# A decoder layer with two expert stages: normalised rows are turned a block later, records go out behind the root, and fc1's bias becomes a column added by Gelu

## The chip, the cores and the metric

The kernel runs on one core of a Trainium2 chip. The time is that of one execution on the device, in microseconds (us). Three executions of the kernel before took 695.67, 696.64 and 699.89 us; their median is 696.64 us.

A core has engines that run side by side and wait for each other by semaphores: TensorE (PE in the profile; PEld is its loading of weights), VectorE (DVE), ScalarE (ACT), GpSimd (POOL) and SyncE (SP). DMA engines, 16 of them, move data. POOL issues all indirect DMAs (gathers and scatters by a list of row numbers), SP most of the plain ones.

## The reference

One layer on x of 4 x 512 rows of 512 numbers:

```python
x = x + attn(layernorm(x))            # gated linear recurrence, three projections and an output projection
x = x + by_class(layernorm(x))        # 4 experts (512x512), one for each token, chosen by its token id
x = x + ffn(layernorm(x))             # 8 experts, the 2 best of each token:
    probs = softmax(x @ gate_w); top-2; shares times alpha[expert]
    h = gelu(x @ fc1_w[e] + fc1_b[e]);  y = h @ fc2_w[e] + fc2_b[e];  out = sum of share * y
```

fc1_b and fc2_b aren't zero. All is float32.

## The kernel before

**Three stages.** The attention stage works on the four sequences. The first expert stage (class experts) works on 19 blocks of 128 rows (`NB2`), the second (top-2 experts) on 39 (`NB3`). A block holds rows of one expert, gathered from DRAM by row number. A matrix product of float32 accuracy is made of three f16 products (`three`, L695 to L697): a high and a low half of the rows, a high and a low half of the weights. 12 matmuls of 512 columns make one product of a block.

**First expert stage, block j.** POOL gathers the rows (`gather2`, L560). TensorE turns them (L860, eight f16 transposes), ScalarE copies them back (L1118), TensorE multiplies (`z2`), ScalarE and VectorE make the hidden rows (L1143, L1572), TensorE turns them (L852), ScalarE and VectorE copy a high and a low half (L1159, L1597), TensorE multiplies again (`out2`), VectorE adds the residual (`x2`, L1587). These rows are scattered to the output by POOL (L576) and normalised for the next stage: VectorE takes statistics, POOL the root and a shift (`root3`, L567 and L569), ScalarE normalises (L1154), SP stores. TensorE turns the normalised rows (`turn_x3`, L852), ScalarE copies them (L1136), and TensorE makes the gate's logits of them (`logits2`, L873). Beside this the second stage's weights are loaded by SP and split into halves, ScalarE L1123 and VectorE L1578, one matrix of 512x512 a block in blocks 2 to 17.

**Records.** Which block and place a token's two choices get is worked out by VectorE in four groups of 5, 4, 5 and 5 blocks of tokens. A record (12 bytes for each of 128 tokens) is scattered by POOL into a table in DRAM (`place`, L594); two for each block of tokens, 38 in all. Groups 0 and 1 are the early ones, and the second stage's first 11 blocks (`EARLY3`) hold only tokens of these. SP reads a block's column of records back (`read_columns`, L452) when all early, or all late, records have landed; POOL's gather of the second stage (`gather3`, L640) waits for a whole group of columns (0 to 4, 5 to 10, 11 to 18, 19 to 38).

**Second expert stage, block j.** TensorE: `z3(j)`, turn the next rows, `out3(j-1)`, turn the hidden rows of j. VectorE scales the first product and adds fc1's bias row (L1806), ScalarE makes Gelu of it (L1177), TensorE turns it, ScalarE and VectorE make the halves (L1184, L1819). VectorE adds fc2's bias row to the second product (L1812) and multiplies by the share (L1815), and POOL adds the rows to the output in DRAM (`add3`, L649), one add after the landing of the one before; there are two buffers of y rows. Bias rows are copied to all 128 partitions by SP: for the first 11 blocks one by one (`early_bias`), then all eight experts (`all_biases`).

**What sets the order.** Each engine runs its own list in program order; the loops over j write the lists out. A wait therefore stops all that stands behind it on its engine.

## Time and profile before

| | us |
|---|---|
| the profiled execution | 697.56 |
| its span, first to last instruction | 695.8 |
| TensorE busy | 600.0 (86%) |
| VectorE busy | 437.5 (63%) |
| ScalarE busy | 298.0 (43%) |
| POOL busy | 245.8 (35%) |

Busy shares are means over stages that differ. The mean granted clock of TensorE is 0.95 of its full speed. A block of a stage begins with the first matmul of its first product; 'block j' in the windows below is cut there. The windows list PE, PEld, DVE, ACT and POOL in this order. Rows give the start and the length of an instruction; an idle time in brackets is that of its engine just before it, with what ended it.

### The profile page before, as it was taken

The numbers are of one execution on the slowest core, as the hardware profiler recorded it, in microseconds if no ns is written. First come the engines' busy times: TensorE is split into PE (matmuls) and PEld (weight loads), VectorE is DVE, ScalarE is ACT, GpSimd is POOL, SyncE is SP. The second block draws the span as 40 slices with busy tenths as digits, with TensorE's granted clock in tenths as the row PEclk, the third lists the DMA queues.
The fourth block names the chain that finished last, engine by engine and source line by source line (L and its number), as shares of the span: only waits on it lengthen the run. The fifth ranks groups of instructions, "written<-read, shape, count | busy, mean of one in ns | idle before, by whom it ended". The sixth has DMA issues, their size and how long they took to land.

```text
span 695.8 us, 10293 instructions
## 1 busy us (share of the span) xinstructions
PE 600.0 (86%) x3071; PEld 381.8 (55%) x3071; DVE 437.5 (63%) x816; ACT 298.0 (43%) x422; POOL 245.8 (35%) x253
## 2 busy tenths in 40 slices
PE   2986998998997999996886889779599999999981
PEld 2764876876876655653443455334255555555540
DVE  6798588787697577686655665444255555555550
ACT  3735666666562366674553542212133322322320
POOL 2011111111013133546737465255334444444421
PEclk9999999999899899998999999999799999999996
DMA  8963654853114747785986359975555444444532
GB/s 302 317 226 121 242 177 179 307 183 123 62 60 151 272 167 268 273 286 160 212 197 179 84 164 143 248 185 93 125 91 91 85 86 84 84 88 91 91 47 30
DMA packets 57067, 110.88 MB, mean 159 GB/s; under 512 B 11960, under 2 KB 12088, under 8 KB 57016
## 3 DMA queue, kind: packets, MB, share of 16 engines
q1 hardware_dynamic: 35416, 60.08, 28.4%
q0 software_dynamic: 14208, 35.46, 23.8%
q10 hardware_dynamic: 7392, 14.68, 5.9%
q8 instruction: 29, 0.48, 0.3%
q14 instruction: 22, 0.18, 0.1%
HBM read 80.59 MB, written 29.62 MB: 158 GB/s over the span
## 4 chain that ended last, share of the span: by engine, by line
PE 45%; DVE 17%; DMA 13%; issue 10%; POOL 6%; ACT 6%; SPq 1%; POOLq 0%; ACTq 0%; DVEq 0%
PE bank L695 13%; PE bank L696 12%; PE bank L697 12%; DMA out_rows<-x_rows,row_of_slot 6%; DMA out_rows<-y_rows,slot_row_of_block 5%; PE bank L852 5%; POOL slots_dram L594 3%; DVE scan_state L1243 3%; DVE scan_state L1246 2%; DVE scan_input L1237 2%; DVE scan_state L1250 2%; DVE scan_input L1234 2%; ACT sigmoid_o L1066 1%; DVE mixed_T L1253 1%; PE bank L755 1%
## 5 line engine op out<-in xcount | busy, mean ns | idle before, releaser
L649 POOL DMA_INDIRECT out_rows<-y_rows,slot_row_of_block x39 | 62.1, 1592 | 131.6 <-DVE y_rows L1815 88.8
L695 PE MATMUL bank<-x_norm_T,attn_w 128*128 128x512 f32 x192 | 76.7, 400 | 7.0 <-ACT g_squared L1074 4.5
L1177 ACT ACTIVATE hidden<-hidden_pre 128x512 f32<-128x512 f32 x39 | 24.6, 630 | 133.0 <-DVE hidden_pre L1806 133.0
L696 PE MATMUL bank<-x_norm_T,attn_w 128*128 128x512 f32 x192 | 75.4, 393 | 0.0
L697 PE MATMUL bank<-x_norm_T,attn_w 128*128 128x512 f32 x192 | 75.3, 392 | 0.0
L695 PE MATMUL bank<-expert_w,hidden_T 128*128 x156 | 59.9, 384 | 2.7 <-DVE hidden_T L1819 2.6
L695 PE MATMUL bank<-expert_w,x_T 128*128 x156 | 60.9, 390 | 1.1 <-DVE x_T L1610 0.8
L696 PE MATMUL bank<-expert_w,x_T 128*128 x156 | 60.6, 389 | 0.0
L697 PE MATMUL bank<-expert_w,x_T 128*128 x156 | 60.2, 386 | 0.0
L696 PE MATMUL bank<-expert_w,hidden_T 128*128 x156 | 59.7, 383 | 0.0
L697 PE MATMUL bank<-expert_w,hidden_T 128*128 x156 | 59.6, 382 | 0.0
L1610 DVE SCALAR_TENSOR_TENSOR x_T<-bank,x_T 128x512 f16<-128x512 f32 x39 | 27.0, 691 | 50.6 <-ACT x_T L1131 50.6
L546 POOL TENSOR_TENSOR ctx_stage<-ctx_stage,g_squared 128x512 f32<-128x512 f32 x12 | 15.9, 1324 | 114.0 <-ACT g_squared L1074 114.0
L1184 ACT ACTIVATE hidden_T<-bank,scales_i 128x512 f16<-128x512 f32 x39 | 26.8, 687 | 57.8 <-PE bank L852 57.8
L852 PE MATMUL bank<-ident,hidden 128*128 128x128 f32 x232 | 36.3, 281 | 14.6 <-ACT hidden L1177 13.4
L594 POOL DMA_INDIRECT slots_dram<-slot_row_of_choice,place_of_choice x38 | 41.2, 1085 | 16.5 <-issue 16.5
L640 POOL DMA_INDIRECT x_rows<-x_rows_dram,slot_row_of_block x39 | 40.3, 1033 | 18.7 <-issue 11.8
L695 PEld LDWEIGHTS bank<-x_norm_T,attn_w 128*128 128x128 f32 x192 | 36.4, 190 | 17.5 <-ACT g_squared L1074 6.9
L852 PEld LDWEIGHTS bank<-ident,hidden 128*128 128x128 f32 x232 | 29.3, 144 | 26.7 <-ACT hidden L1177 15.1
L697 PEld LDWEIGHTS bank<-x_norm_T,attn_w 128*128 128x128 f32 x192 | 36.4, 190 | 7.8
L696 PEld LDWEIGHTS bank<-x_norm_T,attn_w 128*128 128x128 f32 x192 | 36.5, 190 | 7.2
L1806 DVE SCALAR_TENSOR_TENSOR hidden_pre<-bank,undo,fc_bias_rows 128x512 f32<-128x512 f32 x28 | 21.0, 751 | 29.4 <-PE bank L697 28.2
(276 smaller groups left out, 1372.4 us busy)
## 6 DMA issues: line engine op xcount, KB each, us to landing
to_measure<-in_expert_w ACTq DMA_DIRECT2D x14, 1024.0 KB, 6.0
raw<-in_expert_w SPq DMA_DIRECT2D x10, 1024.0 KB, 6.9
x_rows_dram<-x_norm SPq DMA_DIRECT2D x27, 256.0 KB, 2.3
ctx_stage<-in_expert_w SPq DMA_DIRECT2D x6, 1024.0 KB, 6.6
early_bias<-in_fc_b SPq DMA_DIRECT2D x11, 512.0 KB, 5.1
attn_raw<-in_ctxT SPq DMA_DIRECT2D x4, 1024.0 KB, 13.4
x_residual<-in_x SPq DMA_DIRECT2D x16, 256.0 KB, 4.7
x_rows_dram<-x_residual SPq DMA_DIRECT2D x16, 256.0 KB, 4.3
```

The lines of the kernel that those rows point to most:

```text
L594: pool.indirect_dma_start(out=table, out_offset=bass.IndirectOffsetOnAxis(ap=place_i[:, k, t:t + 1], axis=0), in_=vals[:, k, t, :], in_off ...
L640: pool.indirect_dma_start(out=xg[j % 4][:, :], out_offset=None, in_=rows, in_offset=bass.IndirectOffsetOnAxis(ap=cols[:, j, 0:1], axis=0), ...
L649: pool.indirect_dma_start(out=out, out_offset=bass.IndirectOffsetOnAxis(ap=cols[:, j, 1:2], axis=0), in_=yb[:, j % 2, :], in_offset=None, ...
L695: pe.matmul(dst, lhs_lo, rhs[0], start=(n == 0), stop=False)
L696: pe.matmul(dst, lhs_hi, rhs[0], start=False, stop=False)
L697: return pe.matmul(dst, lhs_hi, rhs[1], start=False, stop=last)
L852: last = pe.transpose(dst[:, c * P:(c + 1) * P], src[:, c * P:(c + 1) * P], ident[:, :])
L1177: act.activation(hg[:, :], hb[:, :], ACT.Gelu).then_inc(hg_done, 1)
L1184: act.activation(hgT[:, 0, :], ps_ht[:, :], ACT.Copy, scale=h_scale).then_inc(hgT_hi, 1)
L1243: dve.tensor_tensor_scan(state[:, :], gate[:, :], sig_i[:, :], 0.0, ALU.mult, ALU.add).then_inc(state_done, 1)
L1610: dve.scalar_tensor_tensor(xgT[:, 1, :], ps_xt[:, :], X_SCALE, xgT[:, 0, :], ALU.mult, ALU.subtract).then_inc(xgT_lo, 1)
L1806: dve.scalar_tensor_tensor(hb[:, :], ps_h[:, :], undo[:, 0:1], bias_of(j, 0), ALU.mult, ALU.add).then_inc(hb_done, 1)
```

## The change

In the first expert stage TensorE turns the normalised rows of block j-3 in step j, right after the first product, where it turned those of j-2 at the end of the step; the logits of j-3 come last in the step. ScalarE copies the turned rows after the weights and normalises the rows of j-2 as the last thing of its step. POOL issues a block's records behind the scatter and the root, no longer ahead of them, and they are spread otherwise: 3, 3, 2, 2 for group 0, 3, 4, 1 for group 1, and the last group one step later. In the second stage fc1's bias comes as a column: TensorE turns the raw first product (a plain copy by VectorE), inside the second product of the block before, and ScalarE makes Gelu of the turned product in four pieces of 128 columns, each with its bias column and the scale. SP loads rows of fc2's bias alone, half as long.

```diff
@@ -453,17 +455,14 @@
-                wait(sp, x2_done, (18, 19)[j] if j < 2 else 0)
-                if j == 2:
-                    x3_landed(sp, NB2)
-                    sp.wait_ge(t3_done, NB2)
+                wait(sp, x2_done, (18, 18, 19)[j] if j < 3 else 0)
                 wait(sp, yb_done, j - 2)
                 e = sp.value_load(eb3[0:1, j:j + 1], min_val=0, max_val=E3 - 1)
-                sp.dma_start(bias_e[j % 3][:, :], fc_b[ds(e, 1), :].rearrange("a n -> (a n)").partition_broadcast(P)).then_inc(bias_e_in[j % 3], 16)
+                sp.dma_start(bias_e[j % 3][:, :], fc2_rows[ds(e, 1), :].rearrange("a n -> (a n)").partition_broadcast(P)).then_inc(bias_e_in[j % 3], 16)
...
                 for e in experts:
-                    sp.dma_start(bias[:, e, :], fc_b[e:e + 1, :].rearrange("a n -> (a n)").partition_broadcast(P)).then_inc(bias_in, 16)
+                    sp.dma_start(bias[:, e, :], fc2_rows[e:e + 1, :].rearrange("a n -> (a n)").partition_broadcast(P)).then_inc(bias_in, 16)
@@ -476,8 +475,9 @@
                     read_columns(1)
-                if j >= NB2:
-                    early_bias(j - NB2)
+                if j == NB2:
+                    early_bias(0)
+                    early_bias(1)
@@ -486,8 +486,8 @@
                 early_bias(j)
-                if 3 <= j < 7:
-                    all_biases((2 * j - 6, 2 * j - 5))
+                if j < 2 + E3:
+                    all_biases((j - 2,))
             read_columns(3)
@@ -624,8 +624,8 @@
-            PLACES2 = {10: (0, 0, 3), 11: (0, 3, 3), 12: (0, 6, 4), 14: (1, 0, 4), 15: (1, 4, 4), 19: (2, 0, 4)}
-            PLACES3 = {0: (2, 4, 3), 1: (2, 7, 3), 4: (3, 0, 3), 5: (3, 3, 3), 6: (3, 6, 4)}
+            PLACES2 = {10: (0, 0, 3), 11: (0, 3, 3), 12: (0, 6, 2), 13: (0, 8, 2), 14: (1, 0, 3), 15: (1, 3, 4), 16: (1, 7, 1), 19: (2, 0, 4)}
+            PLACES3 = {0: (2, 4, 3), 1: (2, 7, 3), 5: (3, 0, 3), 6: (3, 3, 3), 7: (3, 6, 4)}
             EXPS2 = {9: 0, 13: 1, 18: 2}
@@ -659,8 +659,6 @@
                     second_exp(EXPS2[j])
-                if j in PLACES2 and j < NB2:
-                    place(*PLACES2[j])
                 if j == 18:
@@ -669,13 +667,13 @@
                     gather3(1)
-                if j == NB2:
+                if j in PLACES2:
                     place(*PLACES2[j])
...
                     gather3(j + 3)
-                if j == 3:
+                if j == 4:
                     second_exp(3)
@@ -920,14 +918,14 @@
                     ranks3((9, 13, 18).index(j))
+                if j >= 3:
+                    turn_x3(j - 3)
                 if j + 1 < NB2:
                     turn_in2(j + 1)
+                out2(j - 1)
+                turn_hidden2(j)
                 if j >= 3:
                     logits2(j - 3)
-                out2(j - 1)
-                turn_hidden2(j)
-                if j >= 2:
-                    turn_x3(j - 2)
@@ -954,23 +952,23 @@
-            def out3(j):
+            def out3(j, between):
                 pe.wait_ge(hgT_lo, j + 1)
...
                     pe.wait_ge(x2_done, NB2)
-                expert3(ps_o, hgT, E3, experts3[j]).then_inc(y3_done, 1)
+                expert3(ps_o, hgT, E3, experts3[j], between).then_inc(y3_done, 1)
             def turn_hidden3(j):
-                pe.wait_ge(hg_done, j + 1)
+                pe.wait_ge(hb_done, j + 1)
                 if j == 0:
...
                     pe.wait_ge(hT_lo, NB2)
-                wait(pe, hgT_lo, j)
-                turn4(ps_ht, hg, ht3_done)
-
-            logits2(NB2 - 3)
+                wait(pe, hg_done, C * j)
+                turn4(ps_ht, hb, ht3_done)
+
+            turn_x3(NB2 - 3)
             turn_in3(0)
@@ -981,18 +979,18 @@
                     z3(j)
-                if j < 2:
-                    logits2(NB2 - 2 + j)
-                if j == 3:
+                if j == 1:
+                    turn_x3(NB2 - 1)
+                if j < 3:
+                    logits2(NB2 - 3 + j)
+                if j == 4:
                     ranks3(3)
...
                     turn_in3(j + 1)
-                if j >= 1:
-                    out3(j - 1)
-                if j < NB3:
-                    turn_hidden3(j)
                 if j == 0:
-                    turn_x3(NB2 - 1)
+                    turn_hidden3(0)
+                else:
+                    out3(j - 1, lambda: turn_hidden3(j) if j < NB3 else None)
@@ -1145,14 +1143,8 @@
                     high_weights(j - 2)
-                if j >= 2:
-
-                    act.wait_ge(rstd3_done, j - 1)
-                    act.wait_ge(x2_done, j - 1)
-                    wait(act, x3_stored[j % 2], 16 * ((j - 2) // 2))
-                    wait(act, t3_done, j - 3)
-                    act.activation(x3b[:, j % 2, :], x2b[:, j % 2, :], ACT.Identity, bias=shift3[:, :],
-                                   scale=rstd3[:, :]).then_inc(x3_done, 1)
+                if j >= 3:
+                    turn_x3(j - 3)
                 if j < NB2:
@@ -1162,28 +1154,38 @@
                     turn_in3(0)
-                if 2 <= j <= NB2:
-                    turn_x3(j - 2)
+                if j >= 2:
+
+                    act.wait_ge(rstd3_done, j - 1)
+                    act.wait_ge(x2_done, j - 1)
+                    wait(act, x3_stored[j % 2], 16 * ((j - 2) // 2))
+                    wait(act, t3_done, j - 3)
+                    act.activation(x3b[:, j % 2, :], x2b[:, j % 2, :], ACT.Identity, bias=shift3[:, :],
+                                   scale=rstd3[:, :]).then_inc(x3_done, 1)
                 if 2 * E3 <= j < 2 + 2 * E3:
...
             for j in range(NB3):
-                act.wait_ge(hb_done, j + 1)
+                if j == 1:
+                    turn_x3(NB2 - 1)
+                if j + 1 < NB3:
+                    turn_in3(j + 1)
                 if j == 0:
                     act.wait_ge(w_lo, 2 * E3)
-                wait(act, ht3_done, j)
-                act.activation(hg[:, :], hb[:, :], ACT.Gelu).then_inc(hg_done, 1)
-                if j + 1 < NB3:
-                    turn_in3(j + 1)
                 act.wait_ge(ht3_done, j + 1)
+                act.wait_ge(b1_done, j + 1)
+                wait(act, hgT_lo, j)
+                for c in range(C):
+                    part = slice(c * P, (c + 1) * P)
+                    act.activation(hg[:, part], ps_ht[:, part], ACT.Gelu, bias=b1j[:, j % 2, c:c + 1],
+                                   scale=undo[:, 0:1]).then_inc(hg_done, 1)
+                act.wait_ge(hg_done, C * (j + 1))
                 if j == 0:
...
                 wait(act, y3_done, j)
-                act.activation(hgT[:, 0, :], ps_ht[:, :], ACT.Copy, scale=h_scale).then_inc(hgT_hi, 1)
-                if j == 0:
-                    turn_x3(NB2 - 1)
+                act.activation(hgT[:, 0, :], hg[:, :], ACT.Copy, scale=h_scale).then_inc(hgT_hi, 1)
@@ -1794,59 +1796,64 @@
-            def bias_of(j, n):
-                cols_of = slice(n * D, (n + 1) * D)
-                return bias_e[j % 3][:, cols_of] if j < EARLY3 else one(bias[:, ds(experts3[j], 1), cols_of])
-
-            def biased_hidden3(j):
+            def bias_of(j):
+                return bias_e[j % 3][:, :] if j < EARLY3 else one(bias[:, ds(experts3[j], 1), :])
+
+            def first_bias(j):
+                if j < NB3:
+                    wait(dve, hg_done, C * (j - 1))
+                    dve.tensor_copy(b1j[:, j % 2, :], one(b1c[:, ds(experts3[j], 1), :])).then_inc(b1_done, 1)
+
+            def hidden3(j):
+                dve.wait_ge(z3_done, j + 1)
+                wait(dve, ht3_done, j)
+                dve.tensor_copy(hb[:, :], ps_h[:, :]).then_inc(hb_done, 1)
+
+            def biased_y3(j):
                 if j < EARLY3:
                     dve.wait_ge(bias_e_in[j % 3], 16 * (j // 3 + 1))
-                dve.wait_ge(z3_done, j + 1)
-                wait(dve, hg_done, j)
-                dve.scalar_tensor_tensor(hb[:, :], ps_h[:, :], undo[:, 0:1], bias_of(j, 0),
-                                         ALU.mult, ALU.add).then_inc(hb_done, 1)
-
-            def biased_y3(j):
                 dve.wait_ge(y3_done, j + 1)
                 wait(dve, added, 16 * (j - 1))
-                dve.scalar_tensor_tensor(yb[:, j % 2, :], ps_o[:, :], undo[:, 1:2], bias_of(j, 1),
+                dve.scalar_tensor_tensor(yb[:, j % 2, :], ps_o[:, :], undo[:, 1:2], bias_of(j),
                                          ALU.mult, ALU.add).then_inc(yb_done, 1)
...
                 dve.wait_ge(hgT_hi, j + 1)
-                dve.scalar_tensor_tensor(hgT[:, 1, :], ps_ht[:, :], h_scale, hgT[:, 0, :],
+                dve.scalar_tensor_tensor(hgT[:, 1, :], hg[:, :], h_scale, hgT[:, 0, :],
                                          ALU.mult, ALU.subtract).then_inc(hgT_lo, 1)
+            load_expert3(0)
+            first_bias(0)
             for j in range(NB3 + 1):
-                if j == EARLY3:
+                if j == EARLY3 + 1:
                     dve.wait_ge(bias_in, 16 * E3)
                 if j < NB3:
-                    biased_hidden3(j)
+                    hidden3(j)
                 if j + 1 < NB3:
                     low_x3(j + 1)
-                if j + 1 >= EARLY3:
-                    load_expert3(j + 1)
+                load_expert3(j + 1)
+                first_bias(j + 1)
+                if j < NB3:
+                    low_hidden3(j)
                 if j - 1 in COLUMNS and j <= NB3:
...
                     biased_y3(j - 1)
-                if j < NB3:
-                    low_hidden3(j)
-                if j == 1:
+                if j == 2:
                     first_choice(3)
-                if j == 2:
+                if j == 3:
                     second_choice(3)
-                if j == 3:
+                if j == 4:
                     places(3)
                     shares(3)
-                if j == 4:
+                if j == 5:
                     late_list()
...
-_INS = ["x", "tid", "ctxT", "wiT", "wfT", "wgT", "gnorm", "woT", "gate_w", "expert_w", "fc_b", "alpha"]
+_INS = ["x", "tid", "ctxT", "wiT", "wfT", "wgT", "gnorm", "woT", "gate_w", "expert_w", "fc1_cols", "fc2_rows", "alpha"]
```

The names `b1c`, `b1j` and `b1sq` are new tiles: the bias columns of all experts, those of a block (two buffers), and a target for their squares. `fc1_cols` and `fc2_rows` are the two halves of the former input `fc_b`, laid out on the host.

POOL's list in the first expert stage, from the gather of block 14 to that of block 15: L560 is the gather, L594 the records, L576 the scatter, L567 and L569 the root and the shift. Before:

```order
L560 DMA x_rows<-x_rows_dram,row_of_slot_91 128x1024
L594 DMA slots_dram<-slot_row_of_choice,place_of_choice 19072x3 x3
L576 DMA out_rows<-x_rows,row_of_slot_91 2176x512
L567 TENSOR_TENSOR rstd_130<-var_eps_129,minus_half 128x1
L569 TENSOR_TENSOR minus_mean_rstd_132<-rstd_130,minus_mean_131 128x1
L560 DMA x_rows<-x_rows_dram,row_of_slot_91 128x1024
```

and with the change:

```order
L560 DMA x_rows<-x_rows_dram,row_of_slot_91 128x1024
L576 DMA out_rows<-x_rows,row_of_slot_91 2176x512
L567 TENSOR_TENSOR rstd_130<-var_eps_129,minus_half 128x1
L569 TENSOR_TENSOR minus_mean_rstd_132<-rstd_130,minus_mean_131 128x1
L594 DMA slots_dram<-slot_row_of_choice,place_of_choice 19072x3 x3
L560 DMA x_rows<-x_rows_dram,row_of_slot_91 128x1024
```

The three records stand behind the root now.

ScalarE's list in one block of the first expert stage: L1118/L1116 copies the f16 turned rows, L1123/L1121 the weights' high half, L1154/L1163 normalises, L1159/L1151 the turned hidden rows, L1136/L1134 the turned normalised rows. Before:

```order
L1143 ACTIVATE hidden_179<-bank,ctx_undo 128x512
L1118 ACTIVATE x_norm_T<-bank 128x1024
L1123 ACTIVATE expert_w<-raw_160,scale_of_matrix 128x2048
L1154 ACTIVATE x_norm<-x_rows,minus_mean_rstd_132,rstd_130 128x512
L1159 ACTIVATE hidden_T<-bank 128x512
L1136 ACTIVATE x_norm_T<-bank 128x512
```

and with the change:

```order
L1141 ACTIVATE hidden_181<-bank,ctx_undo 128x512
L1116 ACTIVATE x_norm_T<-bank 128x1024
L1121 ACTIVATE expert_w<-raw_162,scale_of_matrix 128x2048
L1134 ACTIVATE x_norm_T<-bank 128x512
L1151 ACTIVATE hidden_T<-bank 128x512
L1163 ACTIVATE x_norm<-x_rows,minus_mean_rstd_132,rstd_130 128x512
```

The last three have changed places: the copy for the logits comes first, the normalisation last.

TensorE's list in the second expert stage, at the turning of the hidden rows. Before, it closes the second product and the next block's first product follows:

```order
L697 ISA
L697 MATMUL bank<-expert_w,hidden_T 128x512
L852 MATMUL bank<-ident,hidden_156 128x128 x4
L695 ISA
L695 MATMUL bank<-expert_w,x_T 128x512
L696 MATMUL bank<-expert_w,x_T 128x512
```

and with the change it stands behind the first three of the twelve matmuls:

```order
L850 MATMUL bank<-ident,x_rows_187 128x128 x4
L693 ISA
L693 MATMUL bank<-expert_w,hidden_T 128x512
L694 MATMUL bank<-expert_w,hidden_T 128x512
L695 ISA
L695 MATMUL bank<-expert_w,hidden_T 128x512
L850 MATMUL bank<-ident,hidden_pre 128x128 x4
L693 ISA
L693 MATMUL bank<-expert_w,hidden_T 128x512
L694 MATMUL bank<-expert_w,hidden_T 128x512
```

## Rows read from the trace of the kernel before

**Rows 1.** windows, core 0: us, busy us (instructions) by engine, granted clock, DMA share, GB/s

```profile
253.70:283.80 30.10, 30.10 (x194) 18.15 (x192) 21.31 (x35) 21.32 (x24) 11.49 (x18) 1.00 0.71 245
283.80:374.00 90.20, 72.77 (x448) 42.76 (x447) 60.43 (x134) 48.79 (x55) 52.52 (x53) 0.94 0.75 211
374.00:407.70 33.70, 29.77 (x173) 17.10 (x172) 20.93 (x48) 15.13 (x19) 18.98 (x20) 0.91 0.54 140
407.70:507.00 99.30, 76.23 (x370) 38.73 (x368) 44.01 (x99) 22.64 (x36) 47.73 (x44) 0.90 0.74 159
507.00:670.50 163.50, 163.50 (x867) 88.39 (x865) 90.14 (x136) 48.63 (x81) 67.86 (x52) 1.00 0.49 85
```

**Rows 2.** waits: who waited for whom, us in total, times, longest us

```profile
ACT x_norm L1154 <- POOL minus_mean_rstd L569: 27.5, 11, 5.0
```

**Rows 3.** timeline of block 10: start us, us, engine, line, operation [idle before <- releaser]

```profile
320.19 2.34 DVE L1578 SCALAR_TENSOR_TENSOR expert_w<-raw,scale_of_matrix,expert_w 128x2048 f16<-128x2048 f32 x1
...
320.42 2.98 POOL L594 DMA_INDIRECT slots_dram<-slot_row_of_choice,place_of_choice  x1 [0.30 <-issue]
```

**Rows 4.** chain of waits, second stage's start: start us, us, what

```profile
426.88 14.15 DMA out_rows<-y_rows,slot_row_of_block
...
476.67 6.11 DMA slots_dram<-slot_row_of_choice,place_of_choice
...
492.92 3.44 DMA early_bias<-in_fc_b
```

**Rows 5.** chain of waits, clean blocks of the first stage (L873 logits, L852 the turns)

```profile
256.90 0.85 PE bank L873 x8
260.36 1.04 PE bank L852 x8
```

**Rows 6.** timeline of ScalarE in a clean block of the first stage

```profile
287.20 1.01 ACT L1118 ACTIVATE x_norm_T<-bank 128x1024 f16<-128x1024 f16 x1
288.10 2.00 ACT L1123 ACTIVATE expert_w<-raw,scale_of_matrix 128x2048 f16<-128x2048 f32 x1
...
291.99 0.60 ACT L1136 ACTIVATE x_norm_T<-bank 128x512 f32<-128x512 f32 x1 [0.27 <-PE bank L852]
```

**Rows 7.** timeline of POOL and SP at the last early record

```profile
377.92 0.97 POOL L594 DMA_INDIRECT slots_dram<-slot_row_of_choice,place_of_choice  x1 [0.30 <-issue]
...
389.11 5.05 SPq L452 DMA_DIRECT2D slot_row_of_block<-slots_dram  x5
```

**Rows 8.** DMA issues: KB each, median us to landing; last, the records' landing

```profile
early_bias<-in_fc_b SPq DMA_DIRECT2D x11, 512.0 KB, 5.1
...
fc_bias_rows<-in_fc_b SPq DMA_DIRECT2D x8, 512.0 KB, 11.0
...
x_rows<-x_rows_dram,slot_row_of_block POOLq DMA_INDIRECT x39, 4.3
...
DMA to landing us min/median/max: 1.6/3.3/12.6
```

**Rows 9.** timeline of a steady block, and ScalarE's groups by form (busy us, mean ns)

```profile
521.69 0.60 PE L852 MATMUL bank<-ident,x_rows 128*128 128x128 f32 x4
...
522.00 0.75 DVE L1806 SCALAR_TENSOR_TENSOR hidden_pre<-bank,undo,fc_bias_rows 128x512 f32<-128x512 f32 x1 [1.04 <-PE bank L697]
...
L1177 ACT ACTIVATE hidden<-hidden_pre 128x512 f32<-128x512 f32 x39 | 24.6, 630 | 133.0 <-DVE hidden_pre L1806 133.0
...
L1154 ACT ACTIVATE x_norm<-x_rows,minus_mean_rstd,rstd 128x512 f32<-128x512 f32 x19 | 15.4, 810 | 27.5 <-POOL minus_mean_rstd L569 27.5
...
L1104 ACT ACTIVATE fc_bias_tile<-fc_bias_tile 128x32 f32<-128x32 f32 x1 | 0.2, 217 | 0.0
```

**Rows 10.** chain of waits at the end of the kernel

```profile
675.94 0.76 DVE y_rows L1812
...
678.12 4.47 DMA out_rows<-y_rows,slot_row_of_block
...
683.36 1.55 POOL out_rows L649
```

31 lines of the change are left out of this document (17 added, 14 removed).

## The prediction

> **What bounds the kernel now.** I read the windows first, cut at the starts of blocks. In the first expert stage, blocks 3 to 6 take 30.10 us, 7.53 us each, with TensorE busy throughout; blocks 7 to 15 take 90.20 us, 10.0 us each, with TensorE busy for 72.77. The hand-over to the second stage takes 33.7 us; the second stage's first eleven blocks take 99.3 us, and its next 27 take 163.5, or 6.06 us each, again without a gap [rows 1]. So TensorE sets the pace in the clean stretches, and what can be won lies between 284 and 507 us: 223.2 us that would take 9 x 7.53 + 33.7 + 11 x 6.06 = 168 at the clean pace.
>
> The waits say what ends the gaps in stage one: ScalarE's normalisation waits 27.5 us in 11 waits, the longest 5.0, for the POOL engine's `minus_mean_rstd` [rows 2]. The timeline of block 10 shows why. POOL issues three records and only then the row scatter and the root. One record takes 2.98 us instead of 0.97: it lies beside a VectorE split of expert weights that runs 2.34 us. Both stand in [rows 3]. ScalarE normalises ahead of turning the hidden rows, so TensorE waits with it.
>
> That VectorE instruction reads two SBUF tensors. The Trainium skill (SBUF — State Buffer, on the shared port pair) says that such an instruction and a GpSimd instruction that reads SBUF exclude each other; this trace agrees, with the 2.98.
>
> In stage two the chain of waits runs through DMA landings: the first add of output rows lands 14.15 us after its issue, then the last record takes 6.11, then eight columns are read, then an early bias takes 3.44 [rows 4]; VectorE stood behind that bias.
>
> **Stage one, the cost.** ScalarE now copies the turned normalised rows after the weights' high half, and TensorE needs that copy for the logits at the end of its block. Clean block before: the first product and the second 2.6 us each (12 matmuls at 0.216), logits 0.85, the two f32 turns 1.04 together [rows 5], which leaves 7.53 - 5.2 - 0.85 - 1.04 = 0.45 for the eight f16 turns. Now, from a block's first matmul: product to 2.59, f32 turn to 3.08, f16 turns to 3.53, second product to 6.12, hidden turn to 6.66, logits wanted then. ScalarE: copy of f16 turns from 3.56, its next start 0.90 later (287.20 to 288.10), weights 1.90 more (2.00 long, with 0.1 of overlap), then 0.60 for the copy [rows 6]: ready at 6.96 to 7.0. A new wait of 0.34 us, so 7.87 a block, in the 13 blocks 3 to 15 that split weights: +4.4 us.
>
> **Stage one, the gain.** The root of block j-1 goes ahead of the records, and the normalised rows may come late: ScalarE takes them as the last thing in a block, and the next thing queued behind is the activation 10.6 us after the block's start. The root would be ready at about 2.4 us after the next block's start by the order of the queue (gather 1.3, scatter 1.3, root 0.8 behind the x2 rows at about 7.1), and may be as late as 9 us. That slack of some 6 us covers the 1 to 3 us by which POOL falls behind in a block with four records (4 x 1.3 more, plus up to 2 for the lock). What the records wait for is not on the path until the last one. So 13 blocks take 13 x 7.87 = 102.3 instead of 30.1 + 90.2 = 120.3: 18.0. I give back 4: the DMA share was 0.75 over the 90.2 us [rows 1], which is 67.7 us of full engines for nine blocks that I now want in 70.8. Net 14 us, with 18 and 6 (half of the stalls stay as landings) as ends.
>
> **The hand-over.** Before, the last early record went out at 377.92, 3.9 us after block 16 began; the columns were read from 389.11 for 5.05 us [rows 7], and stage two began 13.5 us after that. Now one record of group 1 is left for POOL's step 16, behind its scatter and root, about 12 us after block 16's start. Landing 3.3 (the median of a record) to 11.2 (as before), 5.05 for the columns, 2 for the last of them, 4.3 for the first gather [rows 8], then 3.5 of TensorE (turn, second product, turn) plus about 1.5 of half clock after a stall: 31 to 39. I take 34: nothing won, plus or minus 4. What is late next is this first gather.
>
> **Stage two, first eleven blocks.** Early biases shrink from 11 x 512 KB to 11 x 256 KB, the full rows from 8 x 512 KB in four blocks to 8 x 256 KB in eight [rows 8], 4.75 MB less at about 160 GB/s moved there. This shortens the landings behind which the adds queue. Bias of block 9 no longer holds the hidden rows back. But group 3's records go a block later, and the eleventh block's gather still waits for them: landing 6, columns 9, gather 6 after the last record. Walking POOL's queue from the start of the stage: records until 18.5, add 0 at 19, landing at 28 to 33; four more adds at 6 to 7 us; three steps with 3, 3 and 4 records at 7 to 8.5; last record at 63 to 70; gather landed at 85 to 87; block 11 at 90 to 96 us after the start, against 99.3. I take 92: 7 us won, ends 0 and 12.
>
> **Stage two, the steady blocks.** TensorE has the same instructions. The wait that the new order adds, for `hidden_pre` inside the second product: block's product ends at 2.59, VectorE starts 0.31 later (521.69 to 522.00), a plain copy of PSUM is between 0.58 and 0.75 long, so it is done at 3.5 to 3.65; TensorE asks at 2.59 + 0.44 + 0.65 = 3.68 [rows 9]. Covered. Then the turn to 4.12, ScalarE from 4.4, four Gelus on 128 columns. The trace has 0.217 us for 32 columns and 0.63 for 512, so 0.30 for 128; bias and scale columns add 0.18 (0.810 against 0.630) [rows 9]: 0.48, overlapped by 0.1, four in 1.6. Copy 0.73, VectorE's low half 0.75, the y rows 1.35 (675.94 to 677.29): VectorE is free at 8.85 and the next product is there at 8.95. So 0, with 0.1 us to spare. Without the fc1 bias pass nothing is saved here, since VectorE was not the bound.
>
> The Trainium skill (VectorE: DVE Perf Modes, on the TRN2 errata) gives ScalarE 172 + columns cycles from PSUM, 0.25 us for 128 columns, and asks for tiles of 512 or more because each instruction pays the fixed part. The 32-column row agrees with its SBUF form within 0.01. By it the four take 1.0 us and the bias pieces cost the same nothing.
>
> **The end.** VectorE now makes the y rows of block 37 after the low half of block 38: at 7.15 us after the last product's start instead of 5.4, and the last add waits for this one to land, 5.24 us from issue to issue [rows 10]. +1.7 us.
>
> **Sum.** 697.56 us (the profiled execution: 695.8 span and 1.8 around it) - 14 - 0 - 7 - 0 + 1.7 = 678.3. The median of the three runs, 696.64, is 0.9 lower; I forecast 678 us. Its own range: 668 (18 and 12 won, hand-over 2 better) to 688.
>
> **Rivals.**
> First, the waits move to the records' chain: last early record and last late record each a block later on POOL, and both gathers stand behind landing and column reads. For it: DMA share 0.75 already, landings of 11 us seen. Against: no weights are loaded by then, and half the bias bytes are gone. Hand-over +6, second stage 0 won: 678 + 6 + 7 = 691. 13%.
> Second, slower: the Gelus. If each piece took as long as a whole tile with bias and scale (0.81), four take 2.95, 1.3 more; VectorE reaches the next hidden rows 1.2 us late, TensorE waits for them inside every second product, 27 x 1.2 = 32 us and 1.3 at the end: about 711. It decides from 0.7 us a piece (19 us / 27). Against: the 32-column row. 4%.
> Third, the records are DMA-bound, and stage one keeps 9 us a block: 4 us won there, 688; it counts as faster. 15%.
> My forecast has 68%.
>
> Within 1% means between 689.7 and 703.6, about what measuring this kernel can tell from no change. Faster 0.84 (forecast, third, and the better side of the first), same 0.12, slower 0.04. The range, to hold eight in ten, reaches from 667 to 691.
>
> **What would show it.** Stage one blocks of 7.9 us with a 0.3 us wait of TensorE for the turned copy; no wait of ScalarE for POOL in blocks 10 to 15; the first gather of stage two as the last thing before its start; add landings near 5 us after the first; one wait of TensorE for the gather of block 11; steady blocks of 6.06; 9.3 us from the last product's start to add 37. Steady blocks over 6.2, or stage one over 8.5, would prove it wrong.

## The result and the profile after

The changed kernel takes 692.47 us (median of 20 runs, 685.29 to 696.04), the kernel before 695.75 us (20 runs, 691.06 to 700.33). The ratio of the two, 95% interval in brackets, is 0.9927 (0.9901 to 0.9953); it leaves out two slow executions of the changed kernel and is not the quotient of these medians. The forecast was 678 us, its range went from 667 to 691; the first rival (the waits move to the records' chain) had said 691. The profiled execution has a span of 691.3 us against 695.8.

The windows of the changed kernel, cut at blocks 3, 7 and 16 of stage one and at blocks 0, 11 and 38 of stage two; columns as in [rows 1]:

```profile
252.80:284.90 32.10, 30.25 (x194) 18.25 (x192) 22.82 (x38) 22.32 (x27) 17.14 (x18) 1.00 0.73 240
284.90:363.70 78.80, 71.53 (x447) 42.38 (x447) 56.51 (x130) 47.44 (x54) 41.79 (x48) 0.96 0.85 231
363.70:404.90 41.20, 29.33 (x169) 16.71 (x169) 23.25 (x51) 16.18 (x20) 26.08 (x26) 0.88 0.48 137
404.90:500.40 95.50, 74.85 (x377) 39.61 (x376) 44.52 (x110) 33.27 (x69) 48.08 (x44) 0.89 0.56 110
500.40:663.90 163.50, 163.50 (x865) 86.79 (x864) 92.86 (x162) 76.16 (x162) 67.63 (x53) 1.00 0.47 86
```

| | before | after | won | forecast |
|---|---|---|---|---|
| start of block 3 | 253.7 | 252.8 | 0.9 | 0 |
| blocks 3 to 15 | 120.3 | 110.9 | 9.4 | 14 |
| hand-over | 33.7 | 41.2 | -7.5 | 0 |
| second stage, 11 blocks | 99.3 | 95.5 | 3.8 | 7 |
| 27 steady blocks | 163.5 | 163.5 | 0 | 0 |
| end | 25.3 | 27.4 | -2.1 | -1.7 |
| span | 695.8 | 691.3 | 4.5 | 19.3 |

Four waits of TensorE of more than 3 us are left, all for gathered rows or for VectorE's copy. The timeline of TensorE, the first instruction behind each (block 14's rows in stage one, the second stage's first rows, the copy of a first product, block 11's rows):

```profile
340.48 1.04 PE L858 MATMUL bank<-ident_f,x_rows 128*128 128x128 f16 x8 [3.76 <-DMA x_rows<-x_rows_dram,row_of_slot]
398.60 1.11 PE L850 MATMUL bank<-ident,x_rows 128*128 128x128 f32 x4 [7.16 <-DMA x_rows<-x_rows_dram,slot_row_of_block]
458.12 0.66 PE L850 MATMUL bank<-ident,hidden_pre 128*128 128x128 f32 x4 [3.65 <-DVE hidden_pre L1810]
494.03 1.11 PE L850 MATMUL bank<-ident,x_rows 128*128 128x128 f32 x4 [10.88 <-DMA x_rows<-x_rows_dram,slot_row_of_block]
```

Block 13, in which the first of them lies, took 14.3 us, block 10 of the second stage 20.0. The clean blocks of stage one take 8.04 us (7.87 in the forecast) and have a small wait each, for the copy of the turned rows, as forecast (0.34 there, 0.46 here):

```profile
300.07 1.06 PE L871 MATMUL bank<-gate_w,x_norm_T 128*128 128x8 f32 x8 [0.46 <-ACT x_norm_T L1134]
```

The chain of waits shows what paces stage one from block 10 on: it runs from landing to landing of the row scatters. POOL starts a scatter only when the one before has landed, and between two stand the gather, the root and the records. This chain was there before the change as well. Between 284 and 380 us the scatters' landings have 44.1% of it before and 74.1% after; what went is the part in which TensorE waited through ScalarE for POOL's root [rows 2].

```profile
321.06 7.64 DMA out_rows<-x_rows,row_of_slot
329.01 1.00 POOL x_rows L560
330.01 1.35 issue
331.57 6.23 DMA out_rows<-x_rows,row_of_slot
338.10 2.70 POOL x_rows L560
340.81 1.15 issue
342.17 7.00 DMA out_rows<-x_rows,row_of_slot
...
377.82 1.24 POOL slots_dram L594
379.06 1.86 issue
380.92 2.44 DMA out_rows<-x_rows,row_of_slot
383.35 3.96 DMA slots_dram<-slot_row_of_choice,place_of_choice
392.73 1.64 DMA slot_row_of_block<-slots_dram
395.21 3.34 DMA x_rows<-x_rows_dram,slot_row_of_block
398.60 1.11 PE bank L850 x4
...
472.93 5.80 DMA slots_dram<-slot_row_of_choice,place_of_choice
487.14 1.65 DMA slot_row_of_block<-slots_dram
489.62 4.36 DMA x_rows<-x_rows_dram,slot_row_of_block
494.03 1.11 PE bank L850 x4
```

The gather at 329.01 is that of block 14's rows. VectorE had freed its buffer by 324.5, but three records (from 325.12, 1.3 us each) stood ahead of it. It landed 11.4 us after its issue, by 340.4; TensorE wanted it at 336.7. After the 3.76 us of idle time the next product's 12 matmuls ran at half clock, 0.43 us each instead of 0.216, which is 2.6 us more; together that is about the 6.3 us by which block 13 is longer than 8.04. The last early record goes out at 383.35, which is 19.6 us after block 16 began; before it was 3.9 [rows 7], the forecast said 12. Behind it come its landing, five columns read, the first gather and its landing, in a row without a gap. That this chain ends the hand-over is new. The waits of TensorE in it, before (374 to 407.7 us):

```profile
PE bank L852 <- ACT x_norm L1154: 3.2, 2, 2.2
PE bank L873 <- ACT x_norm_T L1136: 0.7, 1, 0.7
```

and after (363.7 to 404.9 us), the longest:

```profile
PE bank L850 <- DMA x_rows<-x_rows_dram,slot_row_of_block: 7.2, 1, 7.2
```

Before, TensorE did not wait for the first gather at all. The last late record and block 11 are the same picture with eight columns: SP reads them from 479.45 for 8.03 us.

### The profile page after: what moved, and what is told of

Its sections match the earlier page's. It is cut to its first block, busy times and chain, and to the rows that moved or that the text cites. A ratio compares the mean times of both kernels' runs of the same rounds, so it can differ in the third digit from the quotient of the medians.

```text
span 691.3 us, 10490 instructions
## 1 busy us (share of the span) xinstructions
PE 597.3 (86%) x3071; PEld 380.2 (55%) x3071; DVE 439.6 (64%) x855; ACT 336.5 (49%) x539; POOL 247.8 (36%) x253
## 4 chain that ended last, share of the span: by engine, by line
PE 43%; DVE 19%; DMA 16%; issue 9%; ACT 5%; POOL 4%; SPq 2%; DVEq 0%; POOLq 0%; ACTq 0%
DMA out_rows<-x_rows,row_of_slot 13%; PE bank L693 12%; PE bank L694 12%; PE bank L695 12%; PE bank L850 5%; DVE scan_state L1245 3%; DVE scan_state L1248 2%; DVE scan_input L1239 2%; DVE scan_state L1252 2%; DVE scan_input L1236 2%; DVE mixed_T L1255 2%; ACT sigmoid_o L1064 1%; DMA slots_dram<-slot_row_of_choice,place_of_choice 1%; POOL x_rows L560 1%; DMA x_rows<-x_rows_dram,slot_row_of_block 1%
## 5 line engine op out<-in xcount | busy, mean ns | idle before, releaser
L1824 DVE SCALAR_TENSOR_TENSOR hidden_T<-hidden,scales_i,hidden_T 128x512 f16<-128x512 f32 x39 | 29.3, 751 | 93.9 <-ACT hidden_T L1188 93.9
L1129 ACT ACTIVATE x_T<-bank 128x512 f16<-128x512 f32 x39 | 23.3, 597 | 103.1 <-PE bank L850 103.1
L1182 ACT ACTIVATE hidden<-bank,fc_bias_of_block,undo 128x128 f32<-128x128 f32 x156 | 58.6, 456 | 29.5 <-PE bank L850 29.5
L693 PE MATMUL bank<-expert_w,hidden_T 128*128 x156 | 60.6, 388 | 2.5 <-DVE y_rows L1817 2.5
L695 PE MATMUL bank<-expert_w,hidden_T 128*128 x156 | 60.7, 389 | 0.0
L693 PE MATMUL bank<-expert_w,x_T 128*128 x156 | 60.0, 385 | 0.7 <-DVE x_T L1612 0.7
L694 PE MATMUL bank<-expert_w,hidden_T 128*128 x156 | 60.5, 388 | 0.0
L694 PE MATMUL bank<-expert_w,x_T 128*128 x156 | 59.9, 384 | 0.0
L695 PE MATMUL bank<-expert_w,x_T 128*128 x156 | 59.6, 382 | 0.0
L640 POOL DMA_INDIRECT x_rows<-x_rows_dram,slot_row_of_block x39 | 38.8, 994 | 30.3 <-DMA slot_row_of_block<-slots_dram 19.2
L594 POOL DMA_INDIRECT slots_dram<-slot_row_of_choice,place_of_choice x38 | 39.4, 1037 | 13.6 <-issue 13.3
L850 PE MATMUL bank<-ident,x_rows 128*128 128x128 f32 x156 | 24.6, 282 | 18.0 <-DMA x_rows<-x_rows_dram,slot_row_of_block 18.0
L1188 ACT ACTIVATE hidden_T<-hidden,scales_i 128x512 f16<-128x512 f32 x39 | 28.1, 722 | 22.0 <-PE bank L695 21.9
```

What stands on the lines that cost most here:

```text
L594: pool.indirect_dma_start(out=table, out_offset=bass.IndirectOffsetOnAxis(ap=place_i[:, k, t:t + 1], axis=0), in_=vals[:, k, t, :], in_off ...
L640: pool.indirect_dma_start(out=xg[j % 4][:, :], out_offset=None, in_=rows, in_offset=bass.IndirectOffsetOnAxis(ap=cols[:, j, 0:1], axis=0), ...
L693: pe.matmul(dst, lhs_lo, rhs[0], start=(n == 0), stop=False)
L694: pe.matmul(dst, lhs_hi, rhs[0], start=False, stop=False)
L695: return pe.matmul(dst, lhs_hi, rhs[1], start=False, stop=last)
L850: last = pe.transpose(dst[:, c * P:(c + 1) * P], src[:, c * P:(c + 1) * P], ident[:, :])
```

## The experiments

All are compared by the ratio of times with the kernel before, which was run beside them; its median lay between 695.2 and 700.4 us. A profile is of one execution, and the same code takes different times in it. With the changed kernel's stage one, blocks 3 to 15 took 110.9, 112.8 and 115.9 us in three kernels; with its second stage, the first eleven blocks took 95.5, 95.7, 96.1, 101.7 and 102.3 us in five. So a difference of up to 7 us in one stage of one profile shows nothing by itself; the ratios decide, and waits that come or go in every profile.

**Halves.** First half alone (POOL's order and places, turned rows a step later; the bias as before):

```diff
 # kernel before, and of the change only
+                if j >= 3:
+                    turn_x3(j - 3)              # TensorE, ScalarE
+            PLACES2 = {10: (0, 0, 3), ..., 16: (1, 7, 1), 19: (2, 0, 4)}
+            PLACES3 = {..., 5: (3, 0, 3), 6: (3, 3, 3), 7: (3, 6, 4)}
```

> Theory (records' chain): the first half of the change alone (turned rows a step later, root ahead of the records, records spread over more steps, last group a step later; fc1's bias a row as before). Stage one wins the 9.4 us that the changed kernel won from block 3 to 16, the hand-over loses the 7.5 again, and the second stage's first eleven blocks get longer by 0 to 6, since the late records go out a step later beside the full bias bytes: 695 to 701 us, ratio to before 1.00 to 1.007. Rival (the bias column is what costs): the hand-over's loss comes from the second half, so this kernel keeps the 9.4: about 686, ratio 0.987.

Measured: ratio 1.005 (1.002 to 1.0081). From its profile: blocks 3 to 15 112.8 us, hand-over 43.0, first eleven blocks 105.6.

Second half alone (bias column, half the bias bytes; POOL, places and turns as before):

> Theory: the second half alone (fc1's bias as a column, fc2's rows alone loaded; stage one, records and root as before). Stage one and hand-over as before (120.3 and 33 to 34 us), first eleven blocks 88 to 92 us instead of 99.3 since the last late record is a step earlier than in the changed kernel, end 2 longer: 688 to 692 us, ratio 0.988 to 0.994. Rival (column costs): the first eleven blocks stay at 99 and the steady blocks or the end get longer: 698 and up.

Measured: 0.9926 (0.989 to 0.9963); 121.9, 36.0 and 89.3 us. The windows of the second stage's first eleven blocks, first half alone and second half alone:

```profile
407.90:513.50 105.60, 78.22 (x377) 40.25 (x375) 43.94 (x99) 22.20 (x36) 47.91 (x44) 0.85 0.68 151
```

```profile
409.60:498.90 89.30, 71.97 (x367) 37.75 (x368) 44.30 (x110) 32.94 (x68) 48.35 (x44) 0.94 0.61 117
```

So by these profiles the bias half wins 10.0 us there and the first half loses 6.3; together 3.7, and the changed kernel has 3.8. That the loss comes from putting the last group's records a step later is tested further down. In the hand-over the first half loses 9.3. The bias half alone has the whole gain of the change (0.9926 against 0.9927). The two ratios multiply to 0.9976, so the first half seems to cost less beside the column than alone; the intervals don't settle that. The rival of the first run fell.

What the first half does to the stretch from block 3 to the second stage is the same in six profiles. With the old order it took 154.0, 157.9 and 154.5 us (the kernel before, the bias column alone, and that with full bytes, which comes next), of which the hand-over had 33.7, 36.0 and 34.4. With the new order it took 152.1, 155.8 and 155.6 us (the changed kernel, the first half alone, and the changed kernel with VectorE's arithmetic moved, further down), of which the hand-over had 41.2, 43.0 and 42.8. TensorE waited for the first gather 7.16, 6.30 and 5.32 us in these three, and not at all in the other three. (Four kernels with the new order that wait for one column first, further down, took 150.2 to 159.4 us.)

**Where the bias half wins.** Its rows loaded at full width again (the tiles twice as wide, and the first early biases loaded when the kernel before loads them):

```diff
-                return bias_e[j % 3][:, :] if j < EARLY3 else one(bias[:, ds(experts3[j], 1), :])
+                return bias_e[j % 3][:, D:2 * D] if j < EARLY3 else one(bias[:, ds(experts3[j], 1), D:2 * D])
-        "fc2_rows": given["L0_ffn_fc2_b"],
+        "fc2_rows": np.concatenate([given["L0_ffn_fc1_b"], given["L0_ffn_fc2_b"]], axis=1),
```

> The kernel with the bias column alone, but the bias rows for the second product loaded at full width (512 KB each instead of 256 KB, 19 of them), of which half is used. Theory (the forecast's: the bytes are what the second stage wins): first eleven blocks back to 96 to 100 us instead of 89.4, ratio to before 1.000 to 1.004. Rival (the gain is that VectorE's pass over the first product no longer waits for a bias to land and is a plain copy): 89 to 92 us, ratio 0.990 to 0.995.

Measured: 0.9999 (0.9965 to 1.0032), eleven blocks 96.7 us: the theory. The gain is the bytes, not the column. DMA issues between 410 and 500 us, with the median from issue to landing, first with half the bytes, then with all:

```profile
early_bias<-in_fc_rows SPq DMA_DIRECT2D x10, 256.0 KB, 4.0
slots_dram<-slot_row_of_choice,place_of_choice POOLq DMA_INDIRECT x20, 5.4
x_rows<-x_rows_dram,slot_row_of_block POOLq DMA_INDIRECT x11, 5.2
out_rows<-y_rows,slot_row_of_block POOLq DMA_INDIRECT x9, 5.7
```

```profile
early_bias<-in_fc_rows SPq DMA_DIRECT2D x10, 512.0 KB, 6.9
slots_dram<-slot_row_of_choice,place_of_choice POOLq DMA_INDIRECT x20, 6.7
x_rows<-x_rows_dram,slot_row_of_block POOLq DMA_INDIRECT x10, 7.6
out_rows<-y_rows,slot_row_of_block POOLq DMA_INDIRECT x8, 7.1
```

The landings of records, gathers and adds get 1.3 to 2.4 us shorter with half the bias bytes.

**What stalls stage one.** All early records moved behind it:

```diff
-            PLACES2 = {10: (0, 0, 3), 11: (0, 3, 3), ..., 16: (1, 7, 1), 19: (2, 0, 4)}
+            PLACES2 = {19: (2, 0, 4)}
+                if j == 17:
+                    place(0, 0, 10)
+                    place(1, 0, 8)
```

> The changed kernel with all 18 early records moved behind stage one: they go out in one row in POOL's step 17. It is for its stage one alone. Theory (stage one's stall of 6.3 us at block 13 and the late gathers come from the records, on POOL's queue and on the DMA engines): blocks 7 to 15 take 9 x 8.04 = 72.4 to 74 us instead of 78.8, with no wait for gathered rows. Rival (the weights' megabyte a block fills the DMA engines, records or not): 77 us or more. The hand-over then has 18 records of 1.3 us, so 10 to 15 us longer; whole kernel 697 to 704 us.

Measured: 1.0105 (1.0031 to 1.0178, two runs). Blocks 7 to 15 took 72.8 us, none over 8.25, and TensorE had no wait for gathered rows in them; no scatter's landing is left in their chain of waits. In the three kernels with all records and the changed kernel's stage one they took 78.8, 80.6 and 83.8.

Half of each weight matrix loaded:

```diff
-                    sp.dma_start(raw_of[j % 3][:, :, :], matrix(j))...
+                    sp.dma_start(raw_of[j % 3][:, 0:C // 2, :], matrix(j)[:, 0:C // 2, :])...
```

> The changed kernel with half of each expert weight matrix loaded from DRAM in stage one (the split still works on the whole tile, so half of it holds other numbers); 512 KB less a block, records as they are. Theory (the records and gathers are late since the DMA engines were busy at 0.83 to 0.93 there, so that a scatter lands after 6 to 10 us and POOL waits for it): DMA share falls by a quarter to a third, blocks 7 to 15 take 72.4 to 74 us, the hand-over is 2 to 4 us shorter: 682 to 686 us. Rival (POOL's own time, three records at 1.3 us and a lock of 2 us a step): block 13's stall stays at 4 us or more, 689 to 692.

Measured: 0.9889 (0.9815 to 0.9962, two runs), which is 688 us beside the 695.75 of the kernel before, between theory and rival. Blocks 7 to 15 took 77.9 us against 78.8 to 83.8. My theory for this run fell: TensorE still waited for gathered rows, 0.63 us in block 13 and 3.28 in block 14, so the stall stood a block later. Without records the waits are gone, with half the weights' bytes they are not, so most of the stall is the records'; that the weights' bytes have no part in it is not shown. The DMA issues between 316 and 356 us of the changed kernel, without records, and with half the weight bytes:

```profile
slots_dram<-slot_row_of_choice,place_of_choice POOLq DMA_INDIRECT x8, 8.6
x_rows<-x_rows_dram,row_of_slot POOLq DMA_INDIRECT x4, 10.3
out_rows<-x_rows,row_of_slot POOLq DMA_INDIRECT x4, 9.8
```

```profile
x_rows<-x_rows_dram,row_of_slot POOLq DMA_INDIRECT x5, 6.4
out_rows<-x_rows,row_of_slot POOLq DMA_INDIRECT x5, 7.2
```

```profile
slots_dram<-slot_row_of_choice,place_of_choice POOLq DMA_INDIRECT x10, 8.9
x_rows<-x_rows_dram,row_of_slot POOLq DMA_INDIRECT x5, 9.3
out_rows<-x_rows,row_of_slot POOLq DMA_INDIRECT x4, 9.5
```

With records in between a gather lands after 10.3 us instead of 6.4 (medians of four and five); half the weights' bytes buy 1.0 of that. What in the DMA engines makes a record so dear, its packets or the order in the queue, these rows don't split.

**POOL's order.** The scatter behind the records, so that its wait for the last landing passes meanwhile:

```diff
                 if j >= 1:
-                    scatter_x2(j - 1)
                     root3(j - 1)
+                if j in PLACES2 and j < NB2:
+                    place(*PLACES2[j])
+                if j >= 1:
+                    scatter_x2(j - 1)
```

> The changed kernel with POOL's step in the order gather, root, records, row scatter, so that the wait for the landing of the scatter before (1.4 to 3.8 us in steps 9 to 12) passes while records go out. Theory (POOL's lateness at block 13 is the sum of these waits and the records): the stall of 6.3 us falls to 0 to 4, ratio to before 0.983 to 0.990. Rival (landings set it: the scatter itself starts 4 us later and VectorE's next rows wait for its buffer): 0.993 or more.

Measured: 0.9954 (0.9914 to 0.9993), within the rival's range, and no better than the changed kernel. TensorE waited 5.83 us in block 13, for VectorE, and 2.34 us in block 14, for gathered rows, so the stall did not fall. Blocks 7 to 15 took 83.3 us. The rival's reason, that a scatter which starts later lands later and the next waits for it, fits this but is not shown: the changed kernel's stage one has taken 83.8 us too.

**ScalarE's order.** The copy of the turned rows ahead of the weights' half:

```diff
+                if j >= 3:
+                    turn_x3(j - 3)
                 if 2 <= j < 2 * E3:
                     high_weights(j - 2)
-                if j >= 3:
-                    turn_x3(j - 3)
```

> The changed kernel with one swap on ScalarE: in stage one the copy of the turned normalised rows comes ahead of the high half of the weights. Theory: TensorE's 0.46 us wait for it in 13 blocks goes, 6.0 us, clean blocks 7.55 instead of 8.04; but the last early record is set by POOL's queue, which follows the same blocks, so most of it stays won: 686 to 688 us, ratio 0.987 to 0.990. Rival (stage one is then bound by records and gathers on POOL or by DMA): blocks 10 to 15 keep their length, only blocks 3 to 9 win 0.46 each, 3.2 us: 689.5.

Measured: 0.9902 (0.9867 to 0.9936). Clean blocks fell to 7.3 us, but block 13 took 17.8: blocks 7 to 15 have 79.2 us, and from block 3 to the second stage it is 152.1 us, as in the changed kernel. In this profile the time was lost again at block 13 and in the hand-over (43.6 us). The interval does not tell the theory's ratio from the rival's 0.991.

**Fewer columns.** The first gather of the second stage waits for one column, block 11's too:

```diff
-COLUMNS = (0, 5, EARLY3, EARLY3 + 8, NB3)
+COLUMNS = (0, 1, 5, EARLY3, EARLY3 + 1, EARLY3 + 8, NB3)
```

> The changed kernel, but the first gather of the second stage waits for one column read instead of five, and the gather of its block 11 for one instead of eight. Theory (columns are on the path of both stalls, 4.79 us for five and about 8 for eight): the hand-over loses 3.5 to 4 us, block 11's stall 6 to 7.5: about 682 us, ratio 0.98. Rival (the gather is late for another reason, or another wait takes its place at once, an add's landing or VectorE's wait for the next columns): 689 to 692.

Measured: 0.9811 (0.9766 to 0.9856). Block 11's rows, the same instruction as the last one shown of the changed kernel:

```profile
490.62 1.11 PE L854 MATMUL bank<-ident,x_rows 128*128 128x128 f32 x4 [3.04 <-DMA x_rows<-x_rows_dram,slot_row_of_block]
```

10.88 us became 3.04, and eleven blocks took 86.1 us instead of 95.5. In the hand-over TensorE's wait for the first gather fell from 7.16 us to 2.86, but behind it stands a wait of 2.34 us for ScalarE's normalised rows, and the hand-over took 43.5 us. So the gain of the second stage is shown, that of the hand-over is not.

The last early record in step 15:

```diff
-            PLACES2 = {..., 15: (1, 3, 4), 16: (1, 7, 1), 19: (2, 0, 4)}
+            PLACES2 = {..., 15: (1, 3, 5), 19: (2, 0, 4)}
```

> The kernel that waits for one column first, and its last early record in POOL's step 15 (five there) instead of alone in step 16. Theory (the hand-over hangs on the last early record): it goes out 3 to 4 us sooner, the first gather too, ratio to before 0.975 to 0.978 against 0.981. Rival (the fifth record makes POOL late for the gather of block 18, which is on the path as well): 0.980 to 0.984.

Measured: 0.9822 (0.9771 to 0.9872): no difference. The record now stands ahead of one scatter and one root in POOL's queue, which is 1.8 us of work; it went out 18.8 us after block 16's start (382.22 against 363.4), in the changed kernel after 19.6.

**VectorE's gap.** With one column and the record in step 15, the last group's arithmetic ahead of the low half of the hidden rows (and POOL's part of it, the second choice's exponential, in step 3 instead of 4):

```diff
+                if j == 2:
+                    first_choice(3)
+                ...                               # to late_list() in j == 5
                 if j < NB3:
                     low_hidden3(j)
```

> One column first, last early record in step 15, and on VectorE the last group's arithmetic (choices, places, shares, list of late blocks) ahead of the hidden rows' low half, where VectorE waits 2.2 to 2.8 us for ScalarE, instead of behind the y rows, where the next block's hidden rows queue behind it. Theory (the second stage's waits of TensorE for the copy of the first product, 0.94 + 1.74 + 1.85 + 3.72 = 8.25 us in its steps 3 to 6, come from that arithmetic): 7 us fewer, ratio to before 0.971 to 0.974 against 0.982. Rival (the adds' landings set these steps): 0.979 or more.

Measured: 0.9712 (0.9679 to 0.9746). The reason stands in VectorE's timeline of the changed kernel:

```profile
453.10 0.49 DVE L1820 TENSOR_SCALAR y_rows<-y_rows,slot_row_of_block 128x512 f32<-128x512 f32 x1
453.50 0.16 DVE L1699 TENSOR_SCALAR counts_i<-bank 128x8 int32<-128x8 f32 x1
...
456.90 0.43 DVE L1738 TENSOR_SCALAR column_of_block<-expert_and_column 128x28 int32<-128x28 f32 x1
457.37 0.69 DVE L1810 COPY hidden_pre<-bank 128x512 f32<-128x512 f32 x1
```

3.9 us of small instructions stood between the y rows and the copy of the next first product, and TensorE waited 3.65 for that copy inside the second product. With the move the waits for the copy in steps 3 to 6 are gone.

The same move in the changed kernel alone:

> The changed kernel, only the last group's arithmetic moved into VectorE's gap. Theory (second stage: the forecast's 7 us became 3.8 since blocks 3 to 6 carry this arithmetic ahead of the copied product, on which the bias column now makes TensorE wait inside the second product): first eleven blocks 88 to 90 us instead of 95.5, ratio 0.981 to 0.985. Rival (block 11 waits for the last late record anyway, which POOL issues behind the adds' landings, so time won before it is lost in its stall): 0.990 to 0.993.

Measured: 0.9869 (0.9822 to 0.9916), between theory and rival; eleven blocks took 86.0 us instead of 95.5. TensorE's wait for block 11's rows was as long as ever, 11.49 us, but began 9 us sooner in the stage.

**The last group a step earlier**, as the kernel before has it (choices, places and list with it):

```diff
-            PLACES3 = {..., 5: (3, 0, 3), 6: (3, 3, 3), 7: (3, 6, 4)}
+            PLACES3 = {..., 4: (3, 0, 3), 5: (3, 3, 3), 6: (3, 6, 4)}
+                if j == 1:
+                    logits2(NB2 - 1)
```

> The kernel with the arithmetic in the gap, and the last group one step earlier throughout (logits of the last block at the end of step 1, choices in 1 and 2, records in 4, 5 and 6). Theory (block 11's gather still waits for the last late record, a stall of 3 us and a half clock behind it, 10.9 us for that block): 4 to 5 us less, ratio 0.965 to 0.968. Rival (the shift only moves the wait to VectorE, which waits for the last logits in step 1): as without it, 0.971 to 0.974.

Measured: 0.9663 (0.9628 to 0.9698). Eleven blocks take 74.8 us, 81.0 without this step (66.7 would be the clean pace), and TensorE's wait for block 11's rows, 6.11 us there, is gone. This is the loss that the change took on with its later step: 6.2 us by the profiles, 3.8 by the medians of the two kernels, which were run side by side (675.59 and 671.77 us, with no run of one among those of the other).

With ScalarE's copy ahead of the weights, and in the last block the y rows ahead of the low half:

> The kernel with the last group a step earlier, and ScalarE's copy of the turned rows ahead of the weights in stage one, and in the last block the y rows of block 37 ahead of the low half. Theory: the swap is worth 1 to 3 us (13 waits of 0.46 go, but the stalls at records grow by most of it, as run alone: 0.9902 against 0.9927), the end 1.5 us: ratio 0.960 to 0.964. Rival (stage one's records take all of the swap back): 0.965.

Measured: 666.48 us against 695.54, 0.9586 (0.9545 to 0.9628). That is 0.8% below the kernel without these two steps, more than the theory had. The end did not get shorter (27.6 us): the last adds go out from landing to landing, one each 5.4 us, so y rows that are ready sooner bring nothing. So the gain seems to be the swap's: from block 3 to the second stage it is 145.9 us instead of 150.2, and here shorter blocks did shorten the stretch.

**Two questions on that kernel.** Half of the early records (the second choice's) left out; SP waits for the other nine alone:

```diff
+                    if g < 2 and k == 1:
+                        continue
```

> The fastest kernel so far, with the second choice's records of groups 0 and 1 left out (9 of 18 early records, so that the table lacks them). Theory (the early records, 1.3 us each on POOL and 4 us more until a gather behind them has landed, set the time from block 3 to the second stage, 146 us there): no block over 8.5 us in stage one but one, hand-over up to 5 us shorter, 8 to 12 us in all, ratio 0.942 to 0.947. Rival (POOL's gathers and scatters and the weights' loads set it): within 3 us of that kernel, 0.955 to 0.960.

Measured: 0.9429 (0.9374 to 0.9484). From block 3 to the second stage 131.5 us instead of 145.9; blocks 7 to 15 71.5, hand-over 30.8. Nine records are worth 0.0157 x 695, 11 us, by these ratios, and 8.5 us against the next kernel, which was run beside it (656.27 and 664.81 us): 0.9 to 1.2 us each.

Records ahead of scatter and root again:

```diff
+                if j in PLACES2 and j < NB2:
+                    place(*PLACES2[j])
                 if j >= 1:
                     scatter_x2(j - 1)
                     root3(j - 1)
-                if j in PLACES2:
+                if j == NB2:
                     place(*PLACES2[j])
```

> The fastest kernel so far, with POOL's records of the early groups ahead of scatter and root again, as in the kernel before; ScalarE still normalises as the last thing of its step. Theory (that late place gives 6 us of slack, so what counts is how many records go out a step and not on which side of the root): within 2 us, ratio 0.956 to 0.962. Rival (the order is what removes ScalarE's wait for POOL): waits of 2 to 5 us come back in four or more steps, 0.965 to 0.975.

Measured: 0.9548 (0.9493 to 0.9603), 664.81 us: in time the theory. The waits of the rival came back all the same. ScalarE's waits for the root, in the kernel of 666.48 us and in this one:

```profile
ACT x_norm L1169 <- POOL minus_mean_rstd L573: 10.0, 6, 2.8
ACT x_norm L1171 <- POOL minus_mean_rstd L573: 21.9, 8, 5.7
```

TensorE waited 9.9 us for the normalised rows instead of 0.7, and no longer for gathered rows in stage one, where it had waited 6.14, 1.65 and 1.45 us. One order makes the root late and the other the gather, at the same total. These two kernels are the fastest that compute the layer; they can't be told apart.

## Why the forecast failed, step by step

- **Stage one, the cost:** right in kind, a wait of 0.46 us instead of 0.34, and 8.04 us instead of 7.87 a clean block, which is 2.2 us in 13.
- **Stage one, the gain:** ScalarE's wait for the root went from 27.5 us to 8.3. I had said that none would be left in blocks 10 to 15; waits of 0.8 and 1.1 us are, and up to 1.8 in the hand-over, where alone TensorE waits with it (1.3 us). What failed is "that slack of some 6 us covers the 1 to 3 us by which POOL falls behind". It covers the root, and I had asked only for the root. The gather three blocks ahead stands in the same queue behind the records; it went out 4.5 us late and landed after 11.4 us. Block 13's 6.3 us and the 2.2 us of the clean blocks are 8.5, of which I had given back 4 beforehand, for DMA share. The reason for these 4 is not borne out: with half of the weights' bytes blocks 7 to 15 are 0.9 us shorter, less than the same code varies by, without the records 6.0.
- **The hand-over:** the step that failed most. I put the last early record 12 us after block 16 began, by counting one record behind a scatter and a root. It came at 19.6, since POOL had been paced by scatter landings and records since block 10 and did not get faster with the blocks. Those 7.6 us are the miss: the rest of the sum (landing 4.0, columns and gather, TensorE's part) came to 21.6 us, where I had 19 to 27. I had also taken the records' chain as what ended the hand-over before. It did not: TensorE waited 3.2 and 0.7 us for ScalarE there and never for the first gather, so the chain had slack before and none after. From block 3 to the second stage it is 154.0 us before, 152.1 after, 155.8 with the first half alone and 152.1 with ScalarE's order turned round: a chain of 18 records and the scatters, more than the blocks, ends this stretch. Without records the blocks are clean (72.8 us for nine), with half of them the stretch is 14.4 us shorter. So 9.4 us won in stage one were given back as 7.5 at its end.
- **Second stage:** the sign of both terms was right, the sizes not. The bytes bring 10.0 us for the half alone (7.4 of them by putting the bytes back, and all of the ratio's gain), and the step's delay of the last group costs 6.3; I had netted them at 7. The ends, 0 and 12, held the 3.8.
- **VectorE's arithmetic** was not in the sum at all. With the bias column TensorE waits for the copied product inside the second product, right behind this arithmetic; moved into the gap it gave 1.1% on one kernel (0.9822 to 0.9712) and 0.6% on the other, where the intervals overlap.
- **Steady blocks:** right, 6.06 us. A Gelu piece took 0.456 us on average (0.48 estimated from rows), four in 1.50; ScalarE's timeline of a steady block:

```profile
535.06 1.50 ACT L1182 ACTIVATE hidden<-bank,fc_bias_of_block,undo 128x128 f32<-128x128 f32 x4 [0.49 <-PE bank L850]
```

  The 0.25 us that the Trainium skill (VectorE: DVE Perf Modes, on the TRN2 errata) would give for 128 columns is not what this form takes: with a bias column and a scale column the trace has 0.456.
- **The end:** right, 2.1 against 1.7 us. The y rows of block 37 start 7.7 us after the last product began (671.64 against 663.9), forecast 7.15.
- **The rivals:** the first one is what happened; its hand-over (+6) was near the 7.5 measured. That its sum, 691 us, is so near the 692.5 measured is in part luck: it has nothing won in the second stage, where 3.8 us were, and all 14 us won in stage one, where 9.4 were. I gave it 13% because no weights are loaded by then; with half the weights' bytes the hand-over took 42.0 us against 41.2, so they were not what it hung on. The third (stage one at 9 us a block, 4 us won, 688) has blocks 7 to 15 about right, 8.8 us each, but 9.4 us were won up to there, and given back behind it, which only the first had.

The fault common to these steps: I moved the waits that the profile showed, and did not walk POOL's queue forward from block 10, its landings included.

## What to carry to other kernels

When a stall is removed from a stretch, ask which chain would end the stretch if all blocks were clean, and walk that chain forward with the landings of the trace; if it is as long as now, the gain is a loan. A queue with gathers, scatters and small records in it is one resource: an instruction with slack for itself may take the slack of another behind it. Small arithmetic belongs where its engine waits for another, not where another waits for it. That (1.1%) and waiting for one column instead of eight (0.9927 to 0.9811) were each worth more here than the whole change.
